# The first feed-forward batch normed inside local attention, and a new order of the expert matmuls

### What is the reference?

```python
# inside each of DEPTH = 2 layers, after x = x + o @ wo of the local attention
h = shift_token(x)                       # half of the features come from the token before
mu = h.mean(-1, keepdims=True)
var = h.var(-1, keepdims=True)
h = (h - mu) / jnp.sqrt(var + 1e-05) * lg + lb
h = h @ w1 + b1
a, g = jnp.split(h, 2, axis=-1)
x = x + (a * jax.nn.gelu(g, approximate=False)) @ w2 + b2
...
# experts: 16 routed (top 2 by gate), 2 shared
s = jax.nn.softmax(raw_scores + expert_biases, axis=-1)
topk_vals, topk_idx = jax.lax.top_k(s, TOP_K)
g_topk = jnp.sum(jax.nn.one_hot(topk_idx, N_r, dtype=s.dtype) * topk_vals[..., None], axis=-2)
xe = jnp.einsum('bsd,eod->bseo', u, Wr) + br
routed = jnp.einsum('bse,bseo->bso', g_topk, xe)
shared = (jnp.einsum('bsd,eod->bso', u, Ws) + jnp.sum(bs, axis=0)) / N_s
return u + routed + shared
```

### Which lines change?

Three things are done.

- The norm of feed-forward's batch 0 leaves feed-forward's slot 0. VectorE takes the statistics at the end of local attention's slot NT, and the shift and its half of the normed tile at the end of slot NT + 1; GpSimd takes the power and ScalarE the shifted half at the end of slot NT + 1. NT is 64, and the slots run to NT + 3. This holds in both layers.
- The normed tile `h_normed` is allocated once for both layers, outside feed-forward.
- On TensorE in the experts stage, `fill(n, 0)` and `fill(n, 1)` come ahead of `fill_act(n, 0)`, and `fill(n, 2)` and `fill(n, 3)` ahead of `fill_act(n, 1)`.

```diff
@@ local_attention, GpSimd
+                    if n == NT + 1:
+                        qf["ln"].power(pool, L * NB)
@@ local_attention, ScalarE
                         act.activation(SQ[:, Q_], QK[:, Q_], ACT.Square).then_inc(q["sq"].sem, 1)
+                    if n == NT + 1:
+                        qf["ln"].apply_act(act, L * NB, lambda t: [HB[:, t, HALF:D]], lambda t: [SHB[0][:, t, :]])\
+                          .then_inc(qf["hb"].sem, 1)
@@ local_attention, VectorE
                                           rech.unsqueeze(3).to_broadcast([P, 2, 4, DH]), ALU.mult).then_inc(q["d3"].sem, 1)
+                    if n == NT:
+                        dve.wait_ge(qf["shd"][0].sem, L * NB * 16 + 32)
+                        qf["ln"].stats(dve, L * NB, lambda t: [S[:, t, 0:HALF], SHB[0][:, t, :]])
+                    if n == NT + 1:
+                        qf["ln"].shift(dve, L * NB)
+                        qf["ln"].apply(dve, L * NB, lambda t: [HB[:, t, 0:HALF]], lambda t: [S[:, t, 0:HALF]])\
+                          .then_inc(qf["hb"].sem, 1)
@@ feed_forward, GpSimd
                     if has(0):
-                        ln.power(pool, n)
+                        if has(1):
+                            ln.power(pool, n)
@@ feed_forward, ScalarE
-                    if has(0) and not has(1):
-                        shifted_half()
@@ feed_forward, VectorE
-                    if has(0):
+                    if has(0) and has(1):
                         dve.wait_ge(q["shd"][u].sem, (n - u) * 16 + 32)
                         ln.stats(dve, n, pieces)
...
-                    if has(0):
+                    if has(0) and has(1):
                         ln.shift(dve, n)
@@ experts, TensorE
                 for s in SLOTS:
                     b, c, n, m = items(s)
-                    fill_act(n, 0)
                     fill(n, 0)
                     fill(n, 1)
+                    fill_act(n, 0)
                     if b is not None:
...
                         last.then_inc(at_ps.sem, 1)
-                    fill_act(n, 1)
                     fill(n, 2)
                     fill(n, 3)
+                    fill_act(n, 1)
```

More of the change, by code:

```diff
@@ L180, in program @@
             SHB = [sb(f"s_shifted{u}", [P, TB, D // 2], ctx=layers) for u in range(2)]
+            HB = sb("h_normed", [P, TB, D], ctx=layers)
             VN = [sb(f"v{t}", [P, HEADS, DH + 1], ctx=layers) for t in range(TB)]
@@ L585, in table @@
             return tab[:, t, c, :].unsqueeze(1).to_broadcast([P, HEADS, DH])
+        qf, HB, SHB, HALF = env["sems_f"], env["HB"], env["SHB"], D // 2
         with nc.Block() as block:
@@ L889, in feed_forward @@
         w1t, w2t, gb, b1t, b2t = q["weights"]
-        HB = sb("h_normed", [P, TB, D], ctx=ctx)
+        HB = env["HB"]
         HF = sb("h_t", [P, SEQ], ctx=ctx)
@@ L986, in shifted_half @@
                     def shifted_half():
-                        if has(1):
-                            act.wait_ge(q["tp"].sem, q["tp"].at(n - 1))
+                        act.wait_ge(q["tp"].sem, q["tp"].at(n - 1))
                         ln.apply_act(act, n, lambda t: [HB[:, t, HALF:D]], lambda t: [SHB[u][:, t, :]])\
                           .then_inc(q["hb"].sem, 1)
-                    if has(0) and not has(1):
-                        shifted_half()
                     if has(1):
@@ L1045, in slot @@
                         product(0, CH[0])
-                    if has(0):
-                        if has(1):
-                            dve.wait_ge(q["tp"].sem, q["tp"].at(n - 1))
+                    if has(0) and has(1):
+                        dve.wait_ge(q["tp"].sem, q["tp"].at(n - 1))
                         ln.apply(dve, n, lambda t: [HB[:, t, 0:HALF]], lambda t: [S[:, b * TB + t, 0:HALF]])\
```

### Where does the old version spend its time?

One profiled execution on the slowest core, in us unless ns is written; L12 is line 12 of the kernel. 1 busy time (PEld: TensorE's weight loads), 2 busy tenths in 40 slices (PEclk: granted clock), 3 DMA queues, 4 the chain that ended last, 5 costly groups with the idle time before them and its releaser, 6 DMA issues. The chain is left out here.

```text
span 2555.9 us, 61145 instructions
## 1 busy us (share of the span) xinstructions
PE 2336.5 (91%) x21356; PEld 1504.7 (59%) x21440; DVE 2078.3 (81%) x6003; ACT 1737.0 (68%) x4218; POOL 1410.9 (55%) x1519
## 2 busy tenths in 40 slices
PE   5599999999898999999998966999999998699996
PEld 2277777777565777777775634455555554444443
DVE  7688888888566888888877868988888884588886
ACT  6777877777455778778775656466666667366664
POOL 6777777776224777777754562233333334255555
PEclk8899999999999999999999988899999999799998
DMA  4011111111001111111110016222222220000000
GB/s 128 23 31 36 35 31 35 36 33 38 12 17 46 32 36 36 31 36 35 33 34 14 17 56 189 60 68 74 70 68 74 71 68 17 1 13 13 13 13 17
DMA packets 81087, 108.04 MB, mean 42 GB/s; under 512 B 31956, under 2 KB 57360, under 8 KB 76048
## 3 DMA queue, kind: packets, MB, share of 16 engines
q1 hardware_dynamic: 79744, 103.61, 15.4%
q10 hardware_dynamic: 1040, 0.52, 0.1%
HBM read 48.27 MB, written 16.78 MB: 25 GB/s over the span
## 5 line engine op out<-in xcount | busy, mean ns | idle before, releaser
L1510 DVE TENSOR_REDUCE maxima<-scores_a 128x1 f32<-128x512 f32 (+3 forms) x1024 | 429.5, 480 | 71.5 <-PE scores_a L1408 71.1
L1390 POOL TENSOR_SCALAR_AFFINE_SELECT probs_t<-probs_t 128x384 f32<-128x384 f32 (+1 forms) x512 | 196.7, 409 | 366.2 <-ACT probs_t L1492 366.2
L620 POOL TENSOR_TENSOR rnorm<-sumsq,mhalf 128x16 f32<-128x16 f32 x128 | 372.8, 2912 | 45.8 <-DVE sumsq L860 44.5
L1490 ACT ACTIVATE probs_t<-scores_b 128x1024 f32<-128x1024 f32 x256 | 262.2, 1024 | 162.8 <-PE scores_b L1456 162.8
L616 POOL TENSOR_TENSOR rot_a<-rot_a,rot_b 128x512 f32<-128x512 f32 x128 | 163.6, 1278 | 239.6 <-DVE rot_b L850 239.6
L1406 PE MATMUL scores_a<-k_stack,q_stack 96*128 96x512 bf16 (+3 forms) x1024 | 239.4, 310 | 10.2 <-PEq L1119 8.4
L612 POOL TENSOR_TENSOR rot_a<-rot_a,rot_b 128x512 f32<-128x512 f32 x128 | 216.4, 1691 | 0.0
L771 ACT ACTIVATE o_t<-o_ps 128x512 f32<-128x512 f32 x128 | 76.4, 597 | 192.1 <-PE o_ps L685 192.1
L1408 PE MATMUL scores_a<-mk 128*128 128x128 bf16 x1024 | 194.3, 225 | 0.0
L1421 PE MATMUL o_t_quad<-probs_t,values_quad 128*32 128x512 f32 (+3 forms) x2048 | 178.8, 445 | 2.6 <-POOL probs_t L1390 2.6
L1456 PE MATMUL scores_b<-q_stack,k_stack 128*128 128x384 bf16 (+3 forms) x940 | 164.4, 294 | 16.6 <-issue 9.6
(11 more groups left out here) (215 smaller groups left out, 6667.0 us busy)
## 6 DMA issues: line engine op xcount, KB each, us to landing
vx<-v SPq DMA_DIRECT2D x256, 130.0 KB, 2.3
q_stack<-qk_split SPq DMA_DIRECT2D x96, 192.0 KB
k_stack<-qk_split SPq DMA_DIRECT2D x96, 192.0 KB
qk_split<-qk_parts SPq DMA_DIRECT2D x16, 768.0 KB, 3.9
out_dram<-out SPq DMA_DIRECT2D x16, 256.0 KB, 2.3
s_shifted<-S SPq DMA_DIRECT2D x32, 127.0 KB
wq<-in_L_ffn_wqkv SPq DMA_DIRECT2D x2, 768.0 KB, 5.5
q_stack<-neg_max_parts SPq DMA_DIRECT2D x96, 8.0 KB, 1.8
```

Of the source, the lines that this page charges most:

```text
L620: pool.tensor_tensor(rn[:, :], ss[:, :], mhalf[:, :], ALU.pow).then_inc(q["rn"].sem, 1)
L1390: pool.affine_select(diag, diag, [[0, n_], [1, P]], ALU.is_ge, 0.0, base=0, channel_multiplier=-1).then_inc(cut.sem, 1)
L1490: act.activation(PT[u][c][:, 0:1024], B[:, 0:1024], ACT.Exp).then_inc(ex.sem, 1)
L1510: last = dve.tensor_reduce(MX[g][:, hh % GH, i:i + 1], A[:, OFF[i]:OFF[i] + (i + 1) * P], AX, ALU.max)
```

### What were the times without the change?

| | |
|---|---|
| time, median of 3 runs | 2557.52 us (2557.16 to 2559.41) |
| profiled execution, its own time | 2557.57 us |
| its span in the profile | 2555.9 us |
| PE (TensorE matmul) busy | 2336.5 us, 91% |
| DVE (VectorE) busy | 2078.3 us, 81% |
| ACT (ScalarE) busy | 1737.0 us, 68% |
| POOL (GpSimd) busy | 1410.9 us, 55% |
| last residual add of layer 0's local attention | starts at 648.70 us |
| first and last start of `fill` matmuls (L1706) | 2210.1 and 2536.3 us |

### What did the forecast say?

It took unoverlapped norm work at the change to feed-forward and VectorE's pace in the experts stage as the limits: 2557.5 - 6.6 (norm, two layers) - 7.2 (experts) = 2543.7 us, range 2536.5 to 2551.

### What happened to the run time?

The kernel needs nearly the same time, 0.37% less.

The changed kernel took 2548.05 us (median of 6 runs, 2546.04 to 2549.0) against 2557.78 us of the kernel before in the same comparison (6 runs, 2557.1 to 2559.41). The ratio is 0.9963, with a 95% interval of 0.9953 to 0.9973: 9.7 us less. The profiled execution took 2546.29 us, and its span is 2544.6 us.

What follows compares the result with a forecast made beforehand.

Steps and rivals of the forecast that it cites:

- the experts' term: Experts stage: fills moved ahead of ScalarE's pieces let VectorE gain 0.45 us in each of 16 batches, 7.2 us.
- the norm's term: Change from local attention to feed-forward: moving batch 0's norm saves 3.3 us per layer, 6.6 us for both.
- its 1.7 us of delay: Experts stage: ScalarE's first products come 1.7 us later, but its later waits take that up.
- The forecast's way to a slower kernel: Experts: ScalarE's late products delay normed input and routing 0.9 us per batch, 14.4 us, giving 2565.3 us; chance of slower 0.04.
- the drain grows by about 2.5 us, and 3.3 us stay per layer: Local attention's end: moved norm work lengthens the drain about 2.5 us, leaving 3.3 us of the 5.86 us per layer.
- the right waits: Attention's drain: ScalarE waits for VectorE's shift; exponentials follow it and four norm pieces (1.43 us), output copy 642.17 to about 644.7.
- 0.7 us had been estimated for it: Attention's drain: statistics take 1.77 us of VectorE before the second-last tile's row maximum; 0.7 us reaches the exponentials.
- the 5.86 us that the prediction saw: Feed-forward's start: with the norm already done, TensorE starts about where the statistics did, 5.86 us off each layer's path.

### Why was the prediction right or wrong?

**The outcome and its main cause.** The change took 9.7 us off (2557.78 to 2548.05 us, ratio 0.9963, 0.9953 to 0.9973). The forecast was 13.8 us, of which 7.2 us from the experts and 6.6 us from the moved norm; the measured time lies in its range. The main cause is the order of the expert matmuls. With that part alone, and the norm where it had been, the kernel took 2548.31 us against 2556.94 us, 8.6 us less. With the norm moved alone it took 2554.38 us, 2.6 us less. On top of the new order the norm changed the median by no more than the runs scatter: 2548.05 us with both parts (2546.04 to 2549.0), 2548.31 us with the order alone (2546.27 to 2550.75); each is the median of runs compared with the kernel before of the same series, 9.7 and 8.6 us less. So the experts' term held, and nearly all that is missing of the 13.8 us is missing in the norm's term.

**The experts: right in mechanism and size.** The forecast was that VectorE sets the pace of a slot (there is one for each of the 16 batches), that the matmuls it takes its products from come 0.86 us sooner, that about 0.4 us of this is given back at the projection's bias, and that 0.45 us are left in each slot. The slot went from 21.20 to 20.72 us, 0.48 us. The matmuls did come 0.86 us sooner in the slot. VectorE's waits ahead of its first two products fell from 0.58 and 0.51 us to nothing and 0.33 us, those at the third and fourth stayed at 0.25 and 0.51 us, and a new one of 0.28 us stands at the bias. The stage became 8.6 us shorter in the changed kernel and 7.5 us with the order alone. That ScalarE would take up its 1.7 us of delay also held: its first products of the slot came 1.72 us later, behind a wait of 1.98 us, and its long wait for its third piece is 2.87 us in both kernels. The forecast's way to a slower kernel, that these late products hold up the routing, did not show. What the prediction did not see is that the two moved pairs of matmuls depend on each other. With the first pair alone in front the kernel took 2575.21 us, 18.3 us more than before, since ScalarE's second piece then waits for its one PSUM buffer and holds VectorE's second pair behind it.

**The change of stage: the step that failed is "the drain grows by about 2.5 us, and 3.3 us stay per layer".** The drain is the end of local attention's pipeline, here from the output normalisation of slot NT, the first slot without a new tile, to the last residual add. That feed-forward would start 5.86 us sooner behind it held: its first transpose came 0.76 us behind the last residual add, and 6.54 us before, in layer 0, 5.78 us less. But the drain grew by 3.97 us in layer 0 (14.51 to 18.48 us) and by 5.19 us in layer 1 (14.32 to 19.51 us), and by 5.09 and 6.06 us in the profiled execution of the kernel with the norm moved alone. The forecast named the right waits: ScalarE did stand 2.87 us for the shift, ahead of the exponentials. (Before, these had run ahead of its 2.74 us of idle time, not in it as the forecast has it.) What it lacked was any term for TensorE's clock. The 3.97 us of layer 0 come apart in two runs:

- ScalarE's half of the norm put one slot later, behind its copies of the transposed probabilities: the drain grew by 0.34 us. This is the part of the norm's statistics, which VectorE takes ahead of a row maximum; 0.7 us had been estimated for it.
- ScalarE's wait left in, and TensorE's pause of 1.89 us filled with transposes that serve nothing: it grew by 1.98 us. So the wait is worth 1.64 us. Both parts together, 1.98 us, are a little under the 2.5 us of the forecast, and by just 1.98 us ScalarE's copy of the transposed output came later in the changed kernel's own trace.
- The remaining 1.99 us are TensorE's clock. The granted clock fell to 0.50 (1.2 GHz) behind that pause; from ScalarE's copy to the last residual add it took 8.52 us where it took 6.53 us before and 6.52 us with the pause filled. Eight matmuls of the output projection took 1.92 us instead of 1.16.

In layer 1 the runs do not part the 5.19 us as cleanly. There the clock fell already at the row maximum that the statistics put off, in all four kernels with the norm moved. With ScalarE's half later the drain grew by 2.18 us there, and with the pause filled by 4.77 us.

**The clock's part goes on behind the change of stage.** In layer 0 it was low at feed-forward's start in the kernel before too, there behind 6.58 us of idle TensorE. The change removed that pause, but ended the drain with a falling clock, so that feed-forward's first matmuls ran at 0.50 as they had: its rest took 139.5 us, and 139.2 us before. Where the clock was kept it took about 136: 136.0 us with ScalarE's half later, and 136.1 us in the kernel before with only its pause filled by transposes. Some 3 us of layer 0 thus lay beside the 5.86 us that the prediction saw, and the change as made did not get them. How much it is differs from one execution to the next: with the norm in its old place the same stretch took 139.4 us in the kernel with the new expert order, and 137.8 us in the one with the first pair alone in front. In layer 1 feed-forward's first transposes took 0.63 us in the changed kernel's profiled execution, and 1.09 us in that of the kernel with the norm moved alone. The two layers gained 4.1 us in the first and 1.1 us in the second, so the 4.1 us are partly luck of that execution, whose time (2546.29 us) is 1.8 us under the median.

The Trainium skill, in "TensorE: Matmul & The Clock Gate", section "What's actually happening", says that the slow state is the default and activity is what lifts it. By that rule, a stage's end that leaves TensorE idle is paid for again when work resumes, and these runs agree: filling the pause, with nothing else changed, made the changed kernel's two layers 6.7 us shorter, and those of the kernel before 4.1 us.

**How much of the norm's move was left unused.** With ScalarE's half later the kernel took 2534.47 us against 2556.94 us, 22.5 us less, and the two layers gained 14.5 us instead of 4.1. The place of one group of four ScalarE instructions in its queue decided over 10 us.

**Causal attention, which nothing touched.** In the profiled execution of the changed kernel it took 3.0 us longer (700.9 against 697.9 us). In the seven other profiled executions it took 697.1 to 699.2 us, also in two kernels with both parts of the change (698.2 us with ScalarE's half later, 698.8 us with the pause filled). So the 3.0 us belong to that execution and not to the change. They go with the granted clock at the start of its scores. It stood at 0.50 there for some 41 us in the changed kernel, for 37 to 38 us in the three executions that took 698.8 to 699.2 us, and for some 31 us in the four that took 697.1 to 698.3 us. Why it stays down for longer in one execution is open. The stretch ahead of the layers varied from 95.1 to 97.4 us over these executions, with nothing changed in it.

### What carries over to other kernels?

Work moved into the drain of a pipeline has to be placed by its position in each engine's queue, not by that engine's free time: an instruction that waits for a late result belongs behind whatever others are already waiting for, and here one slot later was worth over 10 us. Where a TensorE pause appears or goes away, its following matmuls have to be priced at the clock that the rows around it show, and the windows of granted clock belong in the sum from the start. A few us of such a sum differ from one execution to the next, so a part of this size is judged by medians of the part alone. Where two engines are fed by one in-order queue of matmuls, and one of them has a single PSUM buffer, half of a reordering can be worse than none, as it was here (18.3 us slower, against 8.6 us faster for the whole).

### What did the runs show of the hardware?

- The granted clock fell at short pauses in an otherwise busy stretch, and not always. In the changed kernel's layer 0 it fell behind a pause of 1.89 us that followed one of 1.04 us. In layer 1 it fell at a pause of 1.73 or 1.74 us at the row maximum, in all four kernels with the norm moved. The row maximum in layer 0, with a pause of 1.38 or 1.39 us, left it at 1.00 in three of them and brought it down in the fourth, the kernel with the norm moved alone. The drain of the kernel before, whose longest pause in layer 0 was 1.22 us, left it at 1.00.
- 16 transposes of 128x128 numbers took 1.91 us at full clock and 3.62 us where the clock had fallen.
- VectorE's shift, a product of 128x4 numbers, took 1.22 us at feed-forward's start (652.35 us in the kernel before), and 0.15 us in the drain of the changed kernel (640.12 us). At the first place GpSimd's addition of 128x512 numbers ran from 652.29 for 1.26 us, and the shift ended with it; at the second GpSimd was idle. The Trainium skill, in "SBUF — State Buffer", section "SBUF: two separate sides", says that these two engines share a pair of ports as a lock that one of them holds for a whole instruction, when VectorE has two inputs in SBUF, as the shift has, and GpSimd reads SBUF too; the two durations agree with it.
